# A fused perceiver layer: which weight units are split in two and which stay plain, who makes the low halves, and the order on ScalarE at the end

## The chip, the cores and the metric

One core of one Trainium2 chip runs the whole layer in one launch. The metric is the device time of an execution in microseconds (us), smaller is better. TensorE (PE) multiplies, VectorE (DVE), ScalarE (ACT) and GpSimd (POOL) work on tiles in SBUF and PSUM, and SyncE (SP) issues the loads and stores. Each engine runs its own instructions in order and waits on semaphores.

## The reference, cut to what matters

x is 128 x 512, the context 2048 x 512, all in float32 except the three feed-forward weights (float16). There are 32 query heads in 8 groups of 4, with 8 key and value heads of 128.

```python
x = x + xattn(layernorm(x), ctx)          # softmax(x ctx^T) ctx
# attention: qkv = layernorm(x) @ w_qkv.T, causal softmax over 128 rows, 32 heads
x = x + attn(layernorm(x)) @ w_dense.T    # w_qkv 6144 x 512, w_dense 512 x 4096
h = silu(n @ W_gate.T) * (n @ W_up.T)     # n = layernorm(x), M = 1792
x = x + h @ W_down.T
```

## The kernel before, in words

**Blocks and units.** The work of the first two thirds is cut into 24 blocks of 512 x 512 weights, each of four units (a unit is 128 contraction rows by 512 columns): blocks 0 to 3 are the context, then come k0 q0 v0 q1 k1 q2 v1 q3 d0 q4 d1 q5 d2 q6 d3 q7 d4 d5 d6 d7, where k, v, q are rows of w_qkv and d0 to d7 are eight slices of w_dense. Units are counted through: q7 is units 76 to 79, d4 80 to 83, d5 84 to 87, d6 88 to 91, d7 92 to 95. A *step* is the product of one unit on TensorE (`for step in STEPS`, from unit 16 on).

**Two ways to multiply a unit.** A *plain* (whole) unit is multiplied as float32 straight from the transposed weights (L511, two instructions). A *split* unit is written as high plus low part in fp32r and takes three products: high x high, high x low, low x high (L526 to L528). `whole_units(b)` (L65) says how many of a block's four units are plain: two in k0 and v0, one in every other block, none in the context.

**The pipeline of a unit.** SP loads a block in four parts into one of five raw slots (L339). VectorE transposes each unit (`turns_to`, L888), ScalarE writes the high part (`turned_highs_to`, L754), GpSimd the low part (`lows_to`, L375), TensorE multiplies. In each step VectorE turns units up to 12 ahead, ScalarE makes highs up to 9 ahead, GpSimd lows up to 8 ahead (`ahead`, L309). A plain unit needs only the turn. Turned tiles lie in six slots for plain and six for split units.

**Attention between the products.** For each group g of heads the stages COPY, XPOSE, SCORE, EXP, PROBS, VALUES, OUT are put on steps by hand (`when`, L294 to L303): q6 has SCORE at step 76, EXP 77, PROBS 81, VALUES 83, OUT 86; q7 has COPY at 80, XPOSE 81, SCORE 83, EXP 84, PROBS 87, VALUES 89, OUT 91; q5 has OUT at 78. In a step VectorE first turns units (at step 76 that is unit 88, the first of block d6), then takes the row maxima of a score (L1017), then scales the values (L1026), then writes the low part of the attention output (L1035). ScalarE does in a step COPY (L814), XPOSE (L825), EXP (L829), PROBS (L836), OUT (L842, the high part of the attention output) and last the highs of that step. `aT_full` (L1034) is the plain part of the attention output for the plain units.

**Norms.** VectorE makes mean and variance, adds eps (L907, L944, L1006), GpSimd raises to -1/2 (L358), VectorE scales, TensorE transposes. The norm before the feed-forward has k = 2.

**Row tiles of the context.** For softmax times context, 7 of the 16 row tiles are split by GpSimd (`split_row`, L387 and L389) and cost three fp32r products; the others are plain (L580, two instructions). All of this lies ahead of unit 16's product.

**Feed-forward.** SP loads gate, up and down weights by transposing DMAs (L342 to L344). TensorE runs `gate_up(f)` for f = 0 to 3 (L695), transposes h (L705) and multiplies with the down weights (L716, L718), in the order gate_up(0), gate_up(1), transpose_h(0), gate_up(2), transpose_h(1), down(0), and so on. ScalarE first waits for the down weights, copies seven of their fourteen tiles to float32 (L854), and then does silu(0) (L861), silu(1), the high part of h (L865), and further copies in turn.

Of the kernel before, what the change touches and what calls it, by code (L numbers as in the profile page):

```python
# [13 lines left out]
P = 128  # L14
# [4 lines left out]
TP_BANKS = 3  # L19
WHOLE_SLOTS, TURN_SLOTS = 6, 6  # L20
TURN_LEAD, HIGH_LEAD, LOW_LEAD = 12, 9, 8
REFILL = 12
PREPARED = 12
ATT_SLOTS = 4
WHOLE_MOST, WHOLE_LEAST = 2, 1
LEAD = 3
WARM_UP, WARM_NORM, WARM_LAST = 7, 6, 9
CTX_SLOTS, SPLIT_ROWS = 6, 7
EPS = 1e-5
# [12 lines left out]
def perceiver_layer_kernel(nc: bass.Bass, x, ctx_in, w_qkv, w_dense, w_gate, w_up, w_down, out):  # L42
# [22 lines left out]
    def whole_units(b):  # L65
        kind, i = BLOCKS[b]
        if kind == "ctx":
            return 0
        return WHOLE_MOST if kind in "kv" and i == 0 else WHOLE_LEAST

    whole = [u % TB < whole_units(u // TB) for u in range(NU)]
    is_ctx = [u < NC for u in range(NU)]
    n_turned = [u - NC for u in range(NU)]
    n_split = [sum(not w for w in whole[:u]) for u in range(NU)]
    n_low = [n - NC for n in n_split]
    n_whole = [sum(whole[:u]) for u in range(NU)]
    whole_list = [u for u in range(NU) if whole[u]]
# [5 lines left out]
    with ExitStack() as ctx:  # L83
# [16 lines left out]
        xT_lo = sb("xT_lo", [P, TB, P], F32R)  # L100
        xT_full = sb("xT_full", [P, 2, P])
        kT = sb("kT", [P, KVH, P])
# [5 lines left out]
        o_sb = sb("o_sb", [P, G * P])  # L108
        aT_full = sb("aT_full", [P, ATT_SLOTS, WHOLE_MOST, P])
        aT_hi = sb("aT_hi", [P, ATT_SLOTS, TB - WHOLE_LEAST, P], F32R)  # L110
        aT_lo = sb("aT_lo", [P, ATT_SLOTS, TB - WHOLE_LEAST, P], F32R)
        warm = sb("warm", [P, BW], BF16)
# [8 lines left out]
        rstd = sb("rstd", [P, 3])  # L121
        var_eps = sb("var_eps", [P, 3])
        minus_half = sb("minus_half", [P, 1])
# [17 lines left out]
        def wt_slot(n):  # L141
# [4 lines left out]
        spare = [t[:].rearrange("p a h t -> p (a h t)") for t in (aT_hi, aT_lo)]  # L146
        row_hi, row_lo = ([w[:, n, :] for n in range(CTX_SLOTS, WT_SLOTS)] + [t[:, 0:BW]]
                          for w, t in zip((wt_hi, wt_lo), spare))
        p_hi, p_lo = ([t[:, (n + 1) * BW:(n + 2) * BW] for n in range(2)] for t in spare)
        assert len(row_hi) == SPLIT_ROWS and ATT_SLOTS * (TB - WHOLE_LEAST) * P >= 3 * BW  # L150

# [59 lines left out]
        turned_hi_ready = sem("turned_hi_ready")  # L211
        turned_lo_ready = sem("turned_lo_ready")
        unit_used = sem("unit_used")
        dense_half = sem("dense_half")
# [51 lines left out]
        def wait_unit_ready(eng, u):  # L266
            if is_ctx[u]:
                eng.wait_ge(lo_ready, u + 1)
            elif whole[u]:
                eng.wait_ge(unit_turned, n_turned[u] + 1)  # L270
            else:
                eng.wait_ge(turned_lo_ready, n_low[u] + 1)

# [6 lines left out]
        def wait_turned_free(eng, u):  # L280

            if whole[u] and n_whole[u] >= WHOLE_SLOTS:
                eng.wait_ge(unit_used, whole_list[n_whole[u] - WHOLE_SLOTS] + 1)
            elif not whole[u] and n_low[u] >= TURN_SLOTS:
                eng.wait_ge(turned_lo_ready, n_low[u] - TURN_SLOTS + 1)

# [67 lines left out]
        def _(pool):  # L354

            def inverse_root(k):
                pool.wait_ge(var_ready, k + 1)
                nc.gpsimd.tensor_tensor(rstd[:, k:k + 1], var_eps[:, k:k + 1], minus_half[:],  # L358
                                        ALU.pow).then_inc(rstd_ready, 1)
# [11 lines left out]
            def lows_to(n):  # L371
                for u in range(done[0], min(n, NU)):
                    if not whole[u]:
                        pool.wait_ge(turned_hi_ready, n_low[u] + 1)
                        nc.gpsimd.tensor_tensor(wt_lo[:, wt_slot(n_split[u]), :],  # L375
                                                turned(u),
                                                wt_hi[:, wt_slot(n_split[u]), :].bitcast(F32),
                                                ALU.subtract).then_inc(turned_lo_ready, 1)
                done[0] = max(done[0], min(n, NU))
# [14 lines left out]
            for r in range(TB):  # L394
                split_row(r)
            inverse_root(0)
            for r in range(TB, SPLIT_ROWS):
                split_row(r)
            lows_to(NC + PREPARED)
            inverse_root(1)  # L400
            for step in STEPS:
                lows_to(ahead(step, LOW_LEAD))
            inverse_root(2)

# [327 lines left out]
        def _(act):  # L732
# [53 lines left out]
            for b in range(NCTX - 1):  # L786
# [9 lines left out]
            act.wait_ge(normT_ready, 3)  # L796
            nc.scalar.activation(xT_full[:].rearrange("p c t -> p (c t)"), norm_bank[1][0][:, 0:2 * P],
                                 ACT.Copy).then_inc(normT_full_ready, 1)
# [49 lines left out]

            act.wait_ge(down_landed, 16)
            act.wait_ge(unit_used, NU)  # L850
# [4 lines left out]

            down_weights(0, 7)
            for f in range(NF + 1):
                if f < NF:
                    n = P * groups[f]
                    act.wait_ge(gate_ready, f + 1)  # L860
                    nc.scalar.activation(silu_sb[f][:, 0:n], gate_bank[f][:, 0:n], ACT.Silu).then_inc(silu_ready, 1)  # L861
                if f >= 1:
                    n = P * groups[f - 1]
# [5 lines left out]
        def _(dve):  # L869
# [22 lines left out]
            def lows_to(n):  # L892
# [5 lines left out]
                done[0] = max(done[0], min(n, NC))  # L898

            def half_stats(k, n, src):  # L900
                nc.vector.bn_stats(stats[:, k, n, :], src[:, n * D // 2:(n + 1) * D // 2]).then_inc(dve_done, 1)
                chain[0] += 1

            def norm(k, src):
                dve.wait_ge(dve_done, chain[0])
                link(nc.vector.bn_aggr(mv[:, k, :], stats[:, k, :, :]))
                nc.vector.tensor_scalar(var_eps[:, k:k + 1], mv[:, k, 1:2], EPS, None, ALU.add).then_inc(var_ready, 1)  # L907
                dve.wait_ge(rstd_ready, k + 1)
# [100 lines left out]

            for step in STEPS:  # L1010
                turns_to(ahead(step, TURN_LEAD))
                for kind, i in due(step, SCORE):
# [73 lines left out]
```

## Time and profile before

| | us |
|---|---|
| median of 3 runs | 156.5 (156.32 to 157.42) |
| the profiled execution's own time | 156.98 |
| span of that execution, first to last instruction | 155.0 |
| TensorE busy | 149.0 (96%) |
| VectorE, ScalarE, GpSimd busy | 101.3, 96.6, 88.6 |

The span is 1.98 us shorter than the execution's own time; the rest lies around it. Times in the trace are us from the span's start. TensorE's matmuls are pipelined and their ends are modelled, so the distance from one start to the next is what a matmul costs, and in the chain of waits a piece is that distance.

### The profile page before, as it was taken

How to read it: one execution, taken by the hardware profiler on the slowest of the kernel's cores; microseconds unless marked ns; L12 is line 12 of the kernel's file. 1: busy time of each engine (PE TensorE's matmuls, PEld its weight loads, DVE VectorE, ACT ScalarE, POOL GpSimd, SP SyncE). 2: the span in 40 equal slices, each digit the busy share in tenths (PEclk: the TensorE clock that was granted, in tenths of full speed). 3: DMA queues.
4: the chain of work that ended last, by engine and by line, in shares of the span. 5: the costliest groups of instructions: out<-in, count | busy, mean ns of one | idle time of the engine just before them, and what ended most of it. 6: DMA issues, size and time to landing. Idle time of an engine off the chain costs nothing.

```text
span 155.0 us, 2551 instructions
## 1 busy us (share of the span) xinstructions
PE 149.0 (96%) x824; PEld 112.2 (72%) x826; DVE 101.3 (65%) x256; ACT 96.6 (62%) x221; POOL 88.6 (57%) x84
## 2 busy tenths in 40 slices
PE   6999999999999999999999999999999998989992
PEld 2888888757566778787777868777687783445992
DVE  0688779984898486687978788796872155014232
ACT  3445559860247896979959598694977101897320
POOL 2399920498137989795987969698697201000000
PEclk9999999999999999999999999999999999999999
DMA  5999999999999999999999999999999999000002
GB/s 135 362 401 327 219 221 220 219 220 222 221 219 221 222 221 221 222 228 221 225 228 225 225 226 221 221 223 223 213 265 222 286 203 267 6 0 0 0 0 68
DMA packets 66445, 31.36 MB, mean 202 GB/s; under 512 B 23040, under 2 KB 64256, under 8 KB 66432
## 3 DMA queue, kind: packets, MB, share of 16 engines
q1 hardware_dynamic: 66288, 30.94, 100.5%
q10 hardware_dynamic: 144, 0.26, 0.6%
q8 instruction: 6, 0.10, 0.3%
q14 instruction: 7, 0.06, 0.2%
HBM read 25.43 MB, written 0.26 MB: 166 GB/s over the span
## 4 chain that ended last, share of the span: by engine, by line
PE 60%; SPq 22%; DMA 9%; ACT 5%; issue 1%; DVE 1%
SPq L339 11%; PE bank L511 7%; DMA ffn_wt<-in_L_ffn_W_down 6%; SPq L342 6%; PE bank L526 6%; PE bank L527 6%; PE bank L528 6%; PE bank L461 5%; SPq L343 5%; PE bank L417 3%; PE bank L695 3%; PE bank L580 3%; ACT wt_hi L854 2%; DMA raw<-in_ctx 2%; PE bank L637 2%; PE bank L593 2%
## 5 line engine op out<-in xcount | busy, mean ns | idle before, releaser
L375 POOL TENSOR_TENSOR wt_lo<-turned_split,wt_hi 128x512 fp32r<-128x512 f32 x58 | 72.9, 1288 | 23.3 <-ACT wt_hi L754 23.1
L754 ACT ACTIVATE wt_hi<-turned_split 128x512 fp32r<-128x512 f32 x58 | 35.0, 622 | 2.3 <-DVE turned_split L888 2.2
L888 DVE STREAM_TRANSPOSE turned_split<-raw 128x512 f32<-128x512 f32 x50 | 32.3, 682 | 0.9 <-POOL wt_lo L375 0.9
L526 PE MATMUL bank<-wt_hi,xT_hi 128*128 128x512 f32 x44 | 22.6, 514 | 0.0
L829 ACT ACTIVATE p_sb<-p_sb,s_negmax 128x128 f32<-128x128 f32 x32 | 12.5, 391 | 8.8 <-DVE s_negmax L1017 8.8
L528 PE MATMUL bank<-wt_hi,xT_lo 128*128 128x512 f32 x44 | 17.4, 394 | 0.0
L527 PE MATMUL bank<-wt_lo,xT_hi 128*128 128x512 f32 x44 | 17.3, 393 | 0.0
L741 ACT ACTIVATE wt_hi<-bank 128x512 fp32r<-128x512 f32 x16 | 9.2, 604 | 10.7 <-PE bank L417 7.1
L511 PE MATMUL bank<-turned_whole,xT_full 128*128 128x512 f32 x28 | 14.1, 595 | 0.1
L888 DVE STREAM_TRANSPOSE turned_whole<-raw 128x512 f32<-128x512 f32 x18 | 12.2, 683 | 0.8 <-DMA raw<-in_L_attn_w_dense 0.8
L695 PE MATMUL bank<-ffn_wt,raw 128*128 128x512 f16 (+1 forms) x64 | 12.6, 352 | 0.0
L895 DVE TENSOR_TENSOR wt_lo<-bank,wt_hi 128x512 fp32r<-128x512 f32 x16 | 10.6, 686 | 3.1 <-ACT wt_hi L741 3.1
L526 PEld LDWEIGHTS bank<-wt_hi,xT_hi 128*128 128x128 f32 x44 | 8.3, 189 | 2.8 <-issue 1.9
L695 PEld LDWEIGHTS bank<-ffn_wt,raw 128*128 128x128 f16 x64 | 6.1, 98 | 5.8 <-issue 0.4
L526 PE MATMUL bank<-wt_hi,aT_hi 128*128 128x512 f32 x21 | 10.2, 484 | 0.0
L527 PEld LDWEIGHTS bank<-wt_lo,xT_hi 128*128 128x128 f32 x44 | 8.4, 190 | 2.4 <-issue 1.9
L1054 DVE TENSOR_TENSOR raw<-bank,raw 128x512 f32<-128x512 f32 (+1 forms) x4 | 2.5, 624 | 11.7 <-ACT raw L861 7.6
L1026 DVE TENSOR_TENSOR o_sb<-bank,s_inv 128x512 f32<-128x512 f32 x8 | 5.5, 692 | 7.0 <-DVE s_inv L1022 3.6
L1017 DVE CUSTOM_DVE_ANT_0 p_sb<-bank,mask 128x128 f32<-128x128 f32 x32 | 7.4, 286 | 3.6 <-PE bank L637 3.6
L528 PEld LDWEIGHTS bank<-wt_hi,xT_lo 128*128 128x128 f32 x44 | 8.3, 188 | 1.9
L654 PEld LDWEIGHTS bank<-v_sb,pT 128*128 128x128 f32 x64 | 8.3, 191 | 1.0 <-issue 0.5
L637 PEld LDWEIGHTS bank<-kT,qT 128*128 128x128 f32 x64 | 8.4, 191 | 0.7
(150 smaller groups left out, 307.7 us busy)
## 6 DMA issues: line engine op xcount, KB each, us to landing
raw<-in_L_attn_w_qkv SPq DMA_DIRECT2D x36, 256.0 KB, 6.7
raw<-in_L_attn_w_dense SPq DMA_DIRECT2D x32, 256.0 KB, 6.8
raw<-in_ctx SPq DMA_DIRECT2D x3, 1024.0 KB, 9.2
ffn_wt<-in_L_attn_w_qkv SPq DMA_DIRECT2D x12, 256.0 KB, 7.7
raw<-in_ctx SPq DMA_DIRECT2D x4, 256.0 KB, 4.1
x_sb<-in_x ACTq DMA_DIRECT2D x1, 256.0 KB, 3.9
out<-raw SPq DMA_DIRECT2D x2, 128.0 KB, 1.8
ffn_wt<-in_L_ffn_W_gate SPq DMA_TRANSPOSE x1, 13.1
```

The costliest lines, as they stand in the source:

```text
L339: sp.dma_start(part, quadrant_src(kind, i, q)).then_inc(raw_landed[slot], 16)
L375: nc.gpsimd.tensor_tensor(wt_lo[:, wt_slot(n_split[u]), :], turned(u), wt_hi[:, wt_slot(n_split[u]), :].bitcast(F32), ALU.subtract).then_i ...
L511: nc.tensor.matmul(dst[:], full, turned(u), start=first, stop=False).then_inc(unit_used, 1)
L526: nc.tensor.matmul(dst[:], hi, w_hi, start=first, stop=False)
L527: nc.tensor.matmul(dst[:], hi, w_lo, start=False, stop=False)
L528: nc.tensor.matmul(dst[:], lo, w_hi, start=False, stop=final).then_inc(unit_used, 1)
L637: mm = nc.tensor.matmul(scores[:, s], qT[:, s], kT[:, g, :], start=True, stop=True)
L695: mm = nc.tensor.matmul(dst[:, 0:n], part[:, c, :], w[:, c, BW * f:BW * f + n], start=(part is x3T_hi and c == 0), stop=(part is x3T_lo an ...
L754: nc.scalar.activation(wt_hi[:, wt_slot(n_split[u]), :], turned(u), ACT.Copy).then_inc(turned_hi_ready, 1)
L829: nc.scalar.activation(p_sb[:, h, :], p_sb[:, h, :], ACT.Exp, bias=s_negmax[:, i, h:h + 1], scale=-1.0, accum_out=s_sum[:, i, h:h + 1]).th ...
L888: nc.vector.transpose(turned(u).rearrange("p (j b) -> p j b", b=32), part).then_inc(unit_turned, 1)
L895: nc.vector.tensor_tensor(wt_lo[:, wt_slot(u), :], tp_of[u][:], wt_hi[:, wt_slot(u), :].bitcast(F32), ALU.subtract).then_inc(lo_ready, 1)
```

## The change

- `whole_units` gives 0 for the last three blocks (d5, d6, d7) and 1 for all others, k0 and v0 included (they had 2). So five plain units become split: 17 plain and 63 split ones instead of 22 and 58.
- In d5, d6, d7 VectorE makes the low parts of five of the twelve units: 86, 87, 91, 94, 95, each seven steps ahead of its product, at the head of the step, behind a wait for ScalarE's high (`turned_low`). GpSimd makes the other seven.
- Turned tiles: four slots for plain, eight for split units.
- Eight context row tiles are split instead of seven.
- `xT_full` is one tile wide instead of two. In d5 to d7 `aT_full` isn't written, and `aT_hi`, `aT_lo` are 512 wide instead of 384.
- GpSimd makes ten instead of twelve units' lows ahead of the second norm's root (seven low tiles, as before).
- In the norms with k = 0 and 1 nothing changes on eps. With k = 2 eps is added to one half's statistics ahead of the last half of the dense product, and the variance goes straight to GpSimd: L907 is gone from behind the aggregation.
- ScalarE does silu(0) ahead of the wait for the down weights and their first seven copies.

```diff
-WHOLE_SLOTS, TURN_SLOTS = 6, 6
-TURN_LEAD, HIGH_LEAD, LOW_LEAD = 12, 9, 8
+WHOLE_SLOTS, TURN_SLOTS = 4, 8
+TURN_LEAD, HIGH_LEAD, LOW_LEAD, DVE_LOW_LEAD = 12, 9, 8, 7
-WHOLE_MOST, WHOLE_LEAST = 2, 1
+PLAIN, SPLIT_DENSE = 1, 3
-CTX_SLOTS, SPLIT_ROWS = 6, 7
+CTX_SLOTS, SPLIT_ROWS = 6, 8
...
     def whole_units(b):
-        kind, i = BLOCKS[b]
-        if kind == "ctx":
+        if BLOCKS[b][0] == "ctx" or b >= NB - SPLIT_DENSE:
             return 0
-        return WHOLE_MOST if kind in "kv" and i == 0 else WHOLE_LEAST
+        return PLAIN
...
+    dve_low = [u // TB >= NB - SPLIT_DENSE and (u % TB == TB - 1 or u % TB == TB - 2 and u // TB != NB - 2)
+               for u in range(NU)]
...
-        xT_full = sb("xT_full", [P, 2, P])
+        xT_full = sb("xT_full", [P, PLAIN, P])
...
             elif not whole[u] and n_low[u] >= TURN_SLOTS:
-                eng.wait_ge(turned_lo_ready, n_low[u] - TURN_SLOTS + 1)
+                wait_low(eng, split_units[n_split[u] - TURN_SLOTS])
...
-                    if not whole[u]:
+                    if not whole[u] and not dve_low[u]:
                         pool.wait_ge(turned_hi_ready, n_low[u] + 1)
...
-            lows_to(NC + PREPARED)
-            inverse_root(1)
+            lows_to(NC + PREPARED - 2)
+            inverse_root(1, var_eps[:, 1:2])
...
-            inverse_root(2)
+            inverse_root(2, mv[:, 2, 1:2])
...
-            act.wait_ge(down_landed, 16)
             act.wait_ge(unit_used, NU)
...
-            down_weights(0, 7)
             for f in range(NF + 1):
                 if f < NF:
                     n = P * groups[f]
                     act.wait_ge(gate_ready, f + 1)
                     nc.scalar.activation(silu_sb[f][:, 0:n], gate_bank[f][:, 0:n], ACT.Silu).then_inc(silu_ready, 1)
+                if f == 0:
+                    act.wait_ge(down_landed, 16)
+                    down_weights(0, 7)
...
+            def turned_low(u):
+                dve.wait_ge(turned_hi_ready, n_low[u] + 1)
+                nc.vector.tensor_tensor(wt_lo[:, wt_slot(n_split[u]), :], turned(u),
+                                        wt_hi[:, wt_slot(n_split[u]), :].bitcast(F32),
+                                        ALU.subtract).then_inc(dve_lo_ready, 1)
...
-                link(nc.vector.bn_aggr(mv[:, k, :], stats[:, k, :, :]))
-                nc.vector.tensor_scalar(var_eps[:, k:k + 1], mv[:, k, 1:2], EPS, None, ALU.add).then_inc(var_ready, 1)
+                nc.vector.bn_aggr(mv[:, k, :], stats[:, k, :, :]).then_inc(var_ready, 1)
...
             for step in STEPS:
+                if step + DVE_LOW_LEAD < NU and dve_low[step + DVE_LOW_LEAD]:
+                    turned_low(step + DVE_LOW_LEAD)
                 turns_to(ahead(step, TURN_LEAD))
...
-                    nc.vector.tensor_copy(aT_full[:, a, 0:w].rearrange("p h t -> p (h t)"), aT_out[:, 0:w * P])
+                    if w:
+                        nc.vector.tensor_copy(aT_full[:, a, 0:w].rearrange("p h t -> p (h t)"), aT_out[:, 0:w * P])
...
             half_stats(2, 0, x2_sb)
+            dve.wait_ge(dve_done, chain[0])
+            link(nc.vector.tensor_scalar(stats[:, 2, 0, 2:3], stats[:, 2, 0, 2:3], EPS * D, None, ALU.add))
             dve.wait_ge(unit_used, NU)
```

## Rows read from the trace of the kernel before

**Rows 1.** The page: busy time by engine, granted clock over forty slices.
```profile
PE 149.0 (96%) x824; PEld 112.2 (72%) x826; DVE 101.3 (65%) x256; ACT 96.6 (62%) x221; POOL 88.6 (57%) x84
...
PEclk9999999999999999999999999999999999999999
```
**Rows 2.** The chain of waits in order of time: start, us, engine, tile, line.
```profile
30.62 0.86 PE bank L580 x2
...
52.88 0.86 PE bank L511 x2
53.74 0.23 PE bank L526
```
**Rows 3.** The timeline of SyncE from 92 us: start, us, line, operation, idle.
```profile
91.87 13.20 SPq L339 DMA_DIRECT2D raw<-in_L_attn_w_dense  x11
```
**Rows 4.** The timeline of VectorE, 96 to 117 us (idle before, releaser in brackets).
```profile
106.57 0.71 DVE L888 STREAM_TRANSPOSE turned_whole<-raw 128x512 f32<-128x512 f32 x1 [0.59 <-DMA raw<-in_L_attn_w_dense]
107.20 0.25 DVE L1017 CUSTOM_DVE_ANT_0 p_sb<-bank,mask 128x128 f32<-128x128 f32 x1
...
110.30 0.55 DVE L1035 TENSOR_TENSOR aT_lo<-bank,aT_hi 128x384 fp32r<-128x384 f32 x1
...
114.61 0.29 DVE L1017 CUSTOM_DVE_ANT_0 p_sb<-bank,mask 128x128 f32<-128x128 f32 x1 [0.78 <-PE bank L637]
...
115.67 0.69 DVE L1026 TENSOR_TENSOR o_sb<-bank,s_inv 128x512 f32<-128x512 f32 x1
```
**Rows 5.** The timeline of ScalarE, 107 to 111 us.
```profile
107.50 0.40 ACT L829 ACTIVATE p_sb<-p_sb,s_negmax 128x128 f32<-128x128 f32 x1 [2.23 <-DVE s_negmax L1017]
...
109.06 0.62 ACT L754 ACTIVATE wt_hi<-turned_split 128x512 fp32r<-128x512 f32 x1
109.58 0.47 ACT L842 ACTIVATE aT_hi<-bank 128x384 fp32r<-128x384 f32 x1
109.96 0.62 ACT L754 ACTIVATE wt_hi<-turned_split 128x512 fp32r<-128x512 f32 x1
110.47 0.67 ACT L814 ACTIVATE qk_sb<-bank,rstd 128x512 f32<-128x512 f32 x1
```
**Rows 6.** The timeline of TensorE, 110 to 118 us.
```profile
110.00 1.02 PE L511 MATMUL bank<-turned_whole,aT_full 128*128 128x512 f32 x2
111.20 0.66 PE L461 MATMUL bank<-ident,qk_sb 128*128 128x128 f32 x4 [0.18 <-ACT qk_sb L814]
...
117.56 0.60 PE L461 MATMUL bank<-ident,o_sb 128*128 128x128 f32 x4
```
**Rows 7.** Groups by form, whole span: busy us, mean ns, idle before, releaser.
```profile
L375 POOL TENSOR_TENSOR wt_lo<-turned_split,wt_hi 128x512 fp32r<-128x512 f32 x58 | 72.9, 1288 | 23.3 <-ACT wt_hi L754 23.1
...
L895 DVE TENSOR_TENSOR wt_lo<-bank,wt_hi 128x512 fp32r<-128x512 f32 x16 | 10.6, 686 | 3.1 <-ACT wt_hi L741 3.1
...
L836 ACT ACTIVATE pT<-bank 128x512 f32<-128x512 f32 x8 | 4.8, 599 | 0.3
```
**Rows 8.** The timeline, 127 to 129 us: the norm before the feed-forward.
```profile
127.51 0.42 DVE L1044 TENSOR_TENSOR raw<-raw,bank 128x256 f32<-128x256 f32 x1 [0.34 <-PE bank L561]
...
128.67 0.15 DVE L907 TENSOR_SCALAR var_eps<-mv 128x1 f32<-128x1 f32 x1
128.91 0.55 POOL L358 TENSOR_TENSOR rstd<-var_eps,minus_half 128x1 f32<-128x1 f32 x1 [7.95 <-DVE var_eps L907]
```
**Rows 9.** The timeline of TensorE from 130 us: the first two gate_up.
```profile
130.96 7.07 PE L695 MATMUL bank<-ffn_wt,raw 128*128 128x512 f16 x32
```
**Rows 10.** The chain of waits from 132 us to the third gate_up.
```profile
132.22 3.75 ACT wt_hi L854 x7
...
135.98 1.28 ACT L861
...
138.65 0.66 PE bank L705 x4
139.30 3.45 PE bank L695 x16
```

More of the change, by code:

```diff
@@ L65, in whole_units @@
     def whole_units(b):
-        kind, i = BLOCKS[b]
-        if kind == "ctx":
+        if BLOCKS[b][0] == "ctx" or b >= NB - SPLIT_DENSE:
             return 0
-        return WHOLE_MOST if kind in "kv" and i == 0 else WHOLE_LEAST
+        return PLAIN
     whole = [u % TB < whole_units(u // TB) for u in range(NU)]
+    dve_low = [u // TB >= NB - SPLIT_DENSE and (u % TB == TB - 1 or u % TB == TB - 2 and u // TB != NB - 2)
+               for u in range(NU)]
+    n_dve_low = [sum(dve_low[:u]) for u in range(NU)]
     is_ctx = [u < NC for u in range(NU)]
@@ L75, in perceiver_layer_kernel @@
     n_low = [n - NC for n in n_split]
+    n_pool_low = [n - d for n, d in zip(n_low, n_dve_low)]
     n_whole = [sum(whole[:u]) for u in range(NU)]
@@ L108, in perceiver_layer_kernel @@
         o_sb = sb("o_sb", [P, G * P])
-        aT_full = sb("aT_full", [P, ATT_SLOTS, WHOLE_MOST, P])
-        aT_hi = sb("aT_hi", [P, ATT_SLOTS, TB - WHOLE_LEAST, P], F32R)
-        aT_lo = sb("aT_lo", [P, ATT_SLOTS, TB - WHOLE_LEAST, P], F32R)
+        aT_full = sb("aT_full", [P, ATT_SLOTS, PLAIN, P])
+        aT_hi = sb("aT_hi", [P, ATT_SLOTS, TB, P], F32R)
+        aT_lo = sb("aT_lo", [P, ATT_SLOTS, TB, P], F32R)
         warm = sb("warm", [P, BW], BF16)
@@ L121, in perceiver_layer_kernel @@
         rstd = sb("rstd", [P, 3])
-        var_eps = sb("var_eps", [P, 3])
+        var_eps = sb("var_eps", [P, 2])
         minus_half = sb("minus_half", [P, 1])
@@ L146, in perceiver_layer_kernel @@
         spare = [t[:].rearrange("p a h t -> p (a h t)") for t in (aT_hi, aT_lo)]
-        row_hi, row_lo = ([w[:, n, :] for n in range(CTX_SLOTS, WT_SLOTS)] + [t[:, 0:BW]]
+        row_hi, row_lo = ([w[:, n, :] for n in range(CTX_SLOTS, WT_SLOTS)] + [t[:, n * BW:(n + 1) * BW] for n in range(2)]
                           for w, t in zip((wt_hi, wt_lo), spare))
-        p_hi, p_lo = ([t[:, (n + 1) * BW:(n + 2) * BW] for n in range(2)] for t in spare)
-        assert len(row_hi) == SPLIT_ROWS and ATT_SLOTS * (TB - WHOLE_LEAST) * P >= 3 * BW
+        p_hi, p_lo = ([t[:, n * BW:(n + 1) * BW] for n in (2, 3)] for t in spare)
+        assert len(row_hi) == SPLIT_ROWS and ATT_SLOTS * TB * P >= 4 * BW
         def split_tiles(b):
@@ L212, in perceiver_layer_kernel @@
         turned_lo_ready = sem("turned_lo_ready")
+        dve_lo_ready = sem("dve_lo_ready")
         unit_used = sem("unit_used")
@@ L271, in wait_unit_ready, with wait_low @@
             else:
-                eng.wait_ge(turned_lo_ready, n_low[u] + 1)
+                wait_low(eng, u)
+        def wait_low(eng, u):
+            if dve_low[u]:
+                eng.wait_ge(dve_lo_ready, n_dve_low[u] + 1)
+            else:
+                eng.wait_ge(turned_lo_ready, n_pool_low[u] + 1)
         def turned(u):
@@ L354, in _, with inverse_root @@
         def _(pool):
-            def inverse_root(k):
+            def inverse_root(k, var):
                 pool.wait_ge(var_ready, k + 1)
-                nc.gpsimd.tensor_tensor(rstd[:, k:k + 1], var_eps[:, k:k + 1], minus_half[:],
+                nc.gpsimd.tensor_tensor(rstd[:, k:k + 1], var, minus_half[:],
                                         ALU.pow).then_inc(rstd_ready, 1)
@@ L395, in _ @@
                 split_row(r)
-            inverse_root(0)
+            inverse_root(0, var_eps[:, 0:1])
             for r in range(TB, SPLIT_ROWS):
                 split_row(r)
-            lows_to(NC + PREPARED)
-            inverse_root(1)
+            lows_to(NC + PREPARED - 2)
+            inverse_root(1, var_eps[:, 1:2])
             for step in STEPS:
                 lows_to(ahead(step, LOW_LEAD))
-            inverse_root(2)
+            inverse_root(2, mv[:, 2, 1:2])
         @block.tensor
@@ L796, in _ @@
             act.wait_ge(normT_ready, 3)
-            nc.scalar.activation(xT_full[:].rearrange("p c t -> p (c t)"), norm_bank[1][0][:, 0:2 * P],
+            nc.scalar.activation(xT_full[:].rearrange("p c t -> p (c t)"), norm_bank[1][0][:, 0:PLAIN * P],
                                  ACT.Copy).then_inc(normT_full_ready, 1)
```

## The prediction

> **What bounds the kernel now.** The page comes first. TensorE is busy for 149.0 of 155.0 us at full granted clock [rows 1], and the list of waits has no wait of TensorE for a low part that GpSimd makes, so at first sight each cycle taken from TensorE shortens the kernel. Two views qualify that.
>
> The timeline of SyncE shows eleven issues of 256 KB back to back in 13.20 us, 1.20 us each, with no wait between them [rows 3]. The weight stream runs at its own pace and takes no notice of TensorE. Near its end something does wait for it: VectorE wants to turn unit 88 (d6's first) and stands idle 0.59 us until the block has landed; it starts at 106.57 [rows 4]. In the code that turn comes, in step 76, ahead of the row maxima of q6's scores, which therefore start at 107.20 [rows 4]. ScalarE waits 2.23 us for them and starts its exponentials at 107.50 [rows 5]. From there it runs without a gap: four exponentials, a high at 109.06, the attention output's high at 109.58, a high at 109.96, and only at 110.47 the copy of q7's projection [rows 5]. TensorE needs that copy for its transposes. It begins its last product before them at 110.00; that plain unit costs 0.86 us [rows 2], so it would be free at 110.86, and it transposes at 111.20 [rows 6]: 0.34 us of waiting. So at step 81 TensorE is held by a chain that begins with a landing, not by its own work. Before that point time saved on TensorE only lengthens this wait; after it TensorE is again the limit up to the feed-forward.
>
> The chain of waits shows the last place: ScalarE starts copying down weights at 132.22, when they have landed, takes 3.75 us for seven tiles, loads a table in 1.28 us, does silu(0), and TensorE transposes h at 138.65 [rows 10]. TensorE had finished the 32 matmuls before at about 137.86: they start at 130.96 [rows 9] and sixteen of them cost 3.45 us [rows 10], 6.9 us in all. It loses 0.79 us there.
>
> **The change part by part.**
>
> *Split for plain.* A plain unit costs 0.86 us of TensorE, a split one three products of 0.23, 0.69 to 0.70 [rows 2]: 0.16 us less for each. Of the five units, k0's and v0's lie ahead of step 81, those of d5 and d6 behind it (0.32 us together), d7's in the last block. The eighth row tile goes from 0.86 us for a plain one [rows 2] to 0.69: 0.16 us, also ahead of step 81. The narrower `xT_full` saves some 0.1 us on ScalarE in front of k0. So 0.16 + 0.16 + 0.16 + 0.1 = 0.6 us are gained before the held point, and I count them at nothing: TensorE comes 0.6 us earlier to a wait that ends with the landing.
>
> *What moves the held point.* Unit 88 is plain before, so ScalarE has no high to make in step 79. Now it has one, and in its order it stands between 109.96 and the copy of q7 in step 80. It costs 0.51 us, as from 109.96 to 110.47 [rows 5]. The high of the attention output in step 78 belongs to d5 and becomes 512 wide: 599 ns [rows 7] for 0.47 [rows 5], 0.12 us. Both are on the chain; the extra high of unit 84 falls into the 2.23 us in which ScalarE waits [rows 5] and costs nothing. TensorE's transposes of q7 therefore start at 111.20 + 0.63 = 111.83: **+0.63 us**. Its wait there grows from 0.34 to 0.34 + 0.6 + 0.63, about 1.6 us.
>
> *From there to the end of the dense product.* d5 and d6 give back **-0.32**. d7 saves 0.16 on TensorE but waits for an attention high that is 0.12 wider: **-0.04**.
>
> *Lows on VectorE.* No row shows VectorE subtracting two SBUF tiles. The nearest are its own low from PSUM, 686 ns [rows 7], and GpSimd's low from the same tiles, 1288 ns [rows 7]; I take 0.64, the first at its pace, as the work is VectorE's. Below nothing it can't go as a whole, since GpSimd isn't waited for: it idles 23.3 us for ScalarE's highs [rows 7]. Units 86 and 87 come ahead of q7's row maxima, for which VectorE now idles 0.78 us until TensorE has the scores [rows 4]. TensorE brings them 0.63 later, so 1.41 us are free, against 2 x 0.64, a low part of the attention output 0.14 wider (0.55 at 384 columns, 0.69 at 512 [rows 4, 7]) and 0.12 later: 1.54. The maxima come 0.13 us late. Behind them is the reciprocal of q6's sums and then o_sb of q6, from 115.67 to 116.36 [rows 4], which TensorE transposes at 117.56 [rows 6]: 1.2 us in hand, less 0.16 for d5's faster unit. So the five lows cost **0**. At 1.29 each the two would be 1.3 us later and TensorE would wait about 0.4 us.
>
> On this the Trainium skill has a rule that speaks against the change (page "SBUF — State Buffer", section "Who interferes with whom"): a VectorE instruction with two SBUF inputs and a GpSimd instruction that reads SBUF share a read interface, and the second to start stands until the first is done. No run here shows it yet. By the rule the sum would be that of the second rival below.
>
> *GpSimd's and the slots' part.* An eighth row tile is a cast and a subtraction more on GpSimd early, where it then waits for highs; two early units move behind the root; the slots are repartitioned. These have the same answer, 0, covered by GpSimd's idle time [rows 7].
>
> *The last norm.* The added eps instruction on half the statistics stands where VectorE idles 0.34 us for TensorE [rows 8]; it is as long as the one removed, 0.15, plus its link. The removed one takes its step, 128.67 to 128.91 [rows 8], off the path: **-0.24**.
>
> *silu first.* The table load and silu(0) need only gate_up's first half, so they come about three us earlier, and TensorE goes on from 137.86: **-0.79**. The copies now follow silu(0). If ten of them, at 3.75 / 7 = 0.54 each [rows 10], start about 133.6, silu(1) stands at about 139, as before, and TensorE wants its h at about 141.8; the cover is some 1.4 us. If the table load came behind the wait for the gate, its 1.28 us would still be covered.
>
> **Sum**: +0.63 - 0.32 - 0.04 - 0.24 - 0.79 = **-0.76 us**. Against the profiled execution, 156.98, that is 156.2. That execution lies 0.48 above the median 156.5, so for the median 155.7 us, 0.5% less.
>
> **The rivals.**
>
> *The held point isn't one.* Then all that TensorE saves counts: 0.6 before step 81, 0.32, 0.04, 0.24, 0.79, and no +0.63: -2.0 us, 154.5. For it: TensorE is busy 96% [rows 1], and 0.34 us is a short wait. Against it: VectorE's 0.59 idle for the landing stands in its order ahead of the maxima, and ScalarE's order is written out. It holds if the landing of d6 or ScalarE's chain came 1.2 us earlier. In between, an unchanged held point (no +0.63), is 155.1.
>
> *VectorE's lows block against GpSimd's, the case that ends slower.* Place: units 86 and 87, while GpSimd makes 88 and 89. If each stands a full GpSimd low, 1.29 [rows 7], VectorE is 2.6 us later; with the 0.13 the maxima are 2.7 late, and 1.0 is in hand, so TensorE waits 1.6 us for o_sb of q6: -0.76 + 1.6 = +0.9, 157.4. From 0.76 us of waiting on it decides the sign. For it: GpSimd has work about then. Against: it has the fewest lows just there (only two of d5's), and one collision of 1.29 costs 0.4 at most, 156.1. This is the rule named above as a mechanism of this kernel; half collisions lie between.
>
> *silu first only moves the wait.* If silu(1) behind ten copies came over 1.4 us late, the 0.79 would return at transpose_h(1): sum 0, 156.5. It takes a later landing of the down weights than 132.2 [rows 10] by over 2 us, or slower copies; nothing in the profile says so.
>
> **How the numbers follow.** The forecast 0.55, the held point not binding (or bound less) 0.22, blocking lows 0.15 (a third of it at the full price), silu's wait moved 0.05, others 0.03. The likeliest's own range is 155.2 to 156.3. To hold eight in ten with both signs it goes from the first rival's 154.3 (0.2 under its sum) to 157.0, leaving out the full blocking. A measurement of this kernel tells about 1%, 1.6 us, from no change. Faster by over that (below 154.9) is the first rival's -2.0 and hardly more: 0.24. Slower by over that (above 158.1) is only a blocking worse than priced: 0.04. The rest, 0.72, is within.
>
> **What the profile would show.** Held point: VectorE's turn of unit 88 again at about 106.6 behind the landing, ScalarE's two highs in a row before the copy of q7, TensorE idle 1.6 us before the transposes at about 111.8; if TensorE isn't idle there, the first rival is right. Lows: five instructions of about 0.65 us on VectorE; a mean over 1.0, or GpSimd's 1288 ns grown, speaks for blocking. Norm: 0.24 us less from the aggregation to the root. Tail: silu(0) ahead of the copies and transpose_h(0) straight behind gate_up(1), without the gap of 0.79. A granted clock under 1.00 after the longer wait at step 81 would make all of it wrong, as would a weight stream that lands elsewhere than 106.5.

## The result and the profile after

The changed kernel takes 155.66 us in the median of 22 runs, the kernel before, timed beside it, 156.31. The ratio is 0.9939, 95% interval 0.9917 to 0.9962: 0.6% or 0.95 us faster, under the 1% that a single measurement tells, but clear in 22 runs. Ratios are taken from fast runs alone, so they differ a little from those of the medians, which lie 0.65 us apart here. The forecast was 155.7. The profiled execution took 155.91 us with a span of 154.1.

The page of the kernel after (busy time by engine, granted clock):

```profile
span 154.1 us, 2579 instructions
PE 147.6 (96%) x831; PEld 112.4 (73%) x833; DVE 104.5 (68%) x258; ACT 98.6 (64%) x225; POOL 90.8 (59%) x86
...
PEclk9999999999999999999999999999999999999999
```

Against [rows 1] TensorE is busy 1.4 us less and VectorE 3.2 us more. The granted clock is 1.00 throughout.

The timeline of VectorE after, 106 to 118 us:

```profile
106.42 0.71 DVE L903 STREAM_TRANSPOSE turned_split<-raw 128x512 f32<-128x512 f32 x1 [0.84 <-DMA raw<-in_L_attn_w_dense]
107.05 0.25 DVE L1039 CUSTOM_DVE_ANT_0 p_sb<-bank,mask 128x128 f32<-128x128 f32 x1
...
110.66 0.68 DVE L917 TENSOR_TENSOR wt_lo<-turned_split,wt_hi 128x512 fp32r<-128x512 f32 x1
111.25 0.70 DVE L903 STREAM_TRANSPOSE turned_split<-raw 128x512 f32<-128x512 f32 x1
111.88 1.14 DVE L917 TENSOR_TENSOR wt_lo<-turned_split,wt_hi 128x512 fp32r<-128x512 f32 x1
...
115.35 0.25 DVE L1039 CUSTOM_DVE_ANT_0 p_sb<-bank,mask 128x128 f32<-128x128 f32 x1
...
116.37 0.69 DVE L1048 TENSOR_TENSOR o_sb<-bank,s_inv 128x512 f32<-128x512 f32 x1
```

The timeline of ScalarE after, 108 to 112 us:

```profile
108.92 0.62 ACT L768 ACTIVATE wt_hi<-turned_split 128x512 fp32r<-128x512 f32 x1
109.44 0.57 ACT L856 ACTIVATE aT_hi<-bank 128x512 fp32r<-128x512 f32 x1
109.92 1.14 ACT L768 ACTIVATE wt_hi<-turned_split 128x512 fp32r<-128x512 f32 x2
110.95 0.67 ACT L828 ACTIVATE qk_sb<-bank,rstd 128x512 f32<-128x512 f32 x1
```

The timeline of TensorE after, the same place and the transposes of q6's output:

```profile
109.60 1.02 PE L525 MATMUL bank<-turned_whole,aT_full 128*128 128x512 f32 x2
111.68 0.66 PE L475 MATMUL bank<-ident,qk_sb 128*128 128x128 f32 x4 [1.06 <-ACT qk_sb L828]
...
117.85 0.60 PE L475 MATMUL bank<-ident,o_sb 128*128 128x128 f32 x4
```

These are the rows of the prediction's held point, the place where TensorE has to wait for a chain of other engines. VectorE stands idle 0.84 us for the landing of d6 (0.59 in the kernel before [rows 4]). ScalarE makes two highs in a row where it made one [rows 5], then the copy. TensorE begins unit 80 at 109.60, is free 0.86 us later, at 110.46, and waits until 111.68: 1.22 us instead of 0.34 [rows 6]. (The idle time in brackets is counted from a modelled end and is shorter; waits of TensorE in the text are from the start of unit 80 plus 0.86.)

The timeline after, from the last half of the dense product to the feed-forward (all engines):

```profile
127.30 0.15 DVE L1068 TENSOR_SCALAR stats<-stats 128x1 f32<-128x1 f32 x1
...
127.61 0.42 DVE L1070 TENSOR_TENSOR raw<-raw,bank 128x256 f32<-128x256 f32 x1 [0.16 <-PE bank L575]
...
128.82 0.55 POOL L371 TENSOR_TENSOR rstd<-mv,minus_half 128x1 f32<-128x1 f32 x1 [9.63 <-DVE mv L927]
...
130.88 7.07 PE L709 MATMUL bank<-ffn_wt,raw 128*128 128x512 f16 x32
132.84 1.28 ACT L873 ACT_TABLE_LOAD   x1 [1.79 <-PE bank L709]
134.14 0.60 ACT L873 ACTIVATE raw<-bank 128x512 f32<-128x512 f32 x1
134.63 5.29 ACT L867 ACTIVATE wt_hi<-ffn_wt 128x512 fp32r<-128x512 f16 x10
...
137.78 0.60 PE L719 MATMUL bank<-ident,raw 128*128 128x128 f32 x4
```

silu(0) now runs ahead of the copies, and the transposes of h follow the 32 matmuls without the gap of [rows 9, 10].

### The profile page after: what moved, and what is told of

It reads as the page before. It is cut to its first block, busy times and chain, and to the rows that moved or that the text cites. A ratio compares the mean times of both kernels' runs of the same rounds, so it can differ in the third digit from the quotient of the medians.

```text
span 154.1 us, 2579 instructions
## 1 busy us (share of the span) xinstructions
PE 147.6 (96%) x831; PEld 112.4 (73%) x833; DVE 104.5 (68%) x258; ACT 98.6 (64%) x225; POOL 90.8 (59%) x86
## 3 DMA queue, kind: packets, MB, share of 16 engines
q1 hardware_dynamic: 66288, 30.94, 99.5%
## 4 chain that ended last, share of the span: by engine, by line
PE 82%; issue 7%; DMA 4%; ACT 3%; POOL 1%; SPq 1%; DVE 1%; POOLq 0%
PE bank L525 9%; PE bank L540 9%; PE bank L542 9%; PE bank L541 9%; PE bank L709 8%; PE bank L475 8%; PE bank L651 5%; PE bank L668 4%; DMA raw<-in_ctx 4%; PE bank L431 3%; PE bank L591 2%; PE bank L607 2%; PE bank L594 2%; PE bank L732 2%; PE bank L730 2%
## 5 line engine op out<-in xcount | busy, mean ns | idle before, releaser
L768 ACT ACTIVATE wt_hi<-turned_split 128x512 fp32r<-128x512 f32 x63 | 37.4, 621 | 2.3 <-DVE turned_split L903 2.3
L903 DVE STREAM_TRANSPOSE turned_split<-raw 128x512 f32<-128x512 f32 x54 | 34.4, 680 | 0.8 <-DMA raw<-in_L_attn_w_dense 0.8
L540 PE MATMUL bank<-wt_hi,xT_hi 128*128 128x512 f32 x45 | 23.4, 520 | 0.0
L903 DVE STREAM_TRANSPOSE turned_whole<-raw 128x512 f32<-128x512 f32 x14 | 9.7, 693 | 3.9 <-DMA raw<-in_L_attn_w_qkv 2.1
L525 PE MATMUL bank<-turned_whole,xT_full 128*128 128x512 f32 x24 | 12.3, 596 | 0.0
L542 PE MATMUL bank<-wt_hi,aT_lo 128*128 128x512 f32 x23 | 9.1, 393 | 0.0
L541 PE MATMUL bank<-wt_lo,aT_hi 128*128 128x512 f32 x23 | 9.0, 393 | 0.0
```

Of the source, the lines that this page charges most:

```text
L525: nc.tensor.matmul(dst[:], full, turned(u), start=first, stop=False).then_inc(unit_used, 1)
L540: nc.tensor.matmul(dst[:], hi, w_hi, start=first, stop=False)
L541: nc.tensor.matmul(dst[:], hi, w_lo, start=False, stop=False)
L542: nc.tensor.matmul(dst[:], lo, w_hi, start=False, stop=final).then_inc(unit_used, 1)
L768: nc.scalar.activation(wt_hi[:, wt_slot(n_split[u]), :], turned(u), ACT.Copy).then_inc(turned_hi_ready, 1)
L903: nc.vector.transpose(turned(u).rearrange("p (j b) -> p j b", b=32), part).then_inc(unit_turned, 1)
```

## The experiments

Three numbers are followed through the traces. **M to T**: from the first row maximum of q6 on VectorE to TensorE's transposes of q7 (in the kernel before 107.20 to 111.20: 4.00 us). **Turn 88**: when VectorE starts the turn of unit 88, which can't begin before d6 has landed. **Feed-forward**: from the first gate_up, and from the first copy of down weights, to the transposes of h (in the kernel before 130.96 and 132.22 to 138.65: 7.69 and 6.43 us). Where a ratio is given, it is to the kernel before, timed beside.

One caution for M to T. Where the maxima begin about when TensorE has the scores, and TensorE then hardly waits, it is 4.16 to 4.18 us (e1, e3, e4, e6, e8, e9, e10). That is TensorE's own way from the scores to the transposes, so a shorter chain on ScalarE would not show in it.

**e1: the last blocks as before, all else changed.**

```diff
-PLAIN, SPLIT_DENSE = 1, 3
+PLAIN, SPLIT_DENSE = 1, 0
```

> The changed kernel with the last three blocks as before: one plain unit each, no low on VectorE; all the rest of the change stays. Theory of the held point: ScalarE has no high of unit 88 ahead of the copy of q7 and a narrower attention high, so TensorE's transposes of q7 start 0.63 us earlier, at about 111.05, and the plain units of d5 to d7 cost 0.36 more behind it: 0.27 us faster than the changed kernel, ratio to before about 0.992. Rival, all that TensorE saves counts: three plain units more cost 0.48 us, ratio about 0.997. The second rival (lows on VectorE block) would also gain here, but in o_sb of q6 and not at the copy of q7.

Measured: 0.9911 (0.9872 to 0.9950). The timelines of VectorE and TensorE in e1:

```profile
107.11 0.29 DVE L1039 CUSTOM_DVE_ANT_0 p_sb<-bank,mask 128x128 f32<-128x128 f32 x1
...
111.29 0.66 PE L475 MATMUL bank<-ident,qk_sb 128*128 128x128 f32 x4
```

M to T is 4.18 us; TensorE comes late in this execution (unit 80 at 110.30, free at 111.16) and hardly waits. The time lies at the theory's 0.992; the rival's 0.997 is outside. Against the changed kernel's 0.9939 the intervals overlap, so the runs don't tell whether the extra splits of d5 to d7 gain or lose.

**e2: the early part alone, in the kernel before.** Its edit is e1's with the old last norm (left out here) and the old order of silu:

```diff
+            act.wait_ge(down_landed, 16)
+            down_weights(0, 7)
             for f in range(NF + 1):
...
-                if f == 0:
-                    act.wait_ge(down_landed, 16)
-                    down_weights(0, 7)
```

> The kernel before with the early part alone: one plain unit in k0 and v0, eight row tiles split, the new slots; the last dense blocks, the norm and the order of silu as before. Theory of the held point: TensorE comes 0.4 to 0.6 us earlier to step 81, waits that much longer for the copy of q7 (0.8 to 0.9 instead of 0.34 us), and the time stays: ratio 1.000, transposes of q7 at about 111.1. Rival, all that TensorE saves counts: 0.5 to 0.6 us faster, ratio 0.9965.

Measured: 0.9931 (0.9887 to 0.9975); the medians of all runs, 156.32 and 156.96, are 0.4% apart. The timelines of VectorE, of TensorE, and of all engines at the feed-forward, in e2:

```profile
106.94 0.71 DVE L902 STREAM_TRANSPOSE turned_whole<-raw 128x512 f32<-128x512 f32 x1 [1.15 <-DMA raw<-in_L_attn_w_dense]
...
111.57 0.66 PE L475 MATMUL bank<-ident,qk_sb 128*128 128x128 f32 x4 [1.12 <-ACT qk_sb L828]
...
131.32 7.07 PE L709 MATMUL bank<-ffn_wt,raw 128*128 128x512 f16 x32
132.00 3.75 ACT L867 ACTIVATE wt_hi<-ffn_wt 128x512 fp32r<-128x512 f16 x7 [0.50 <-DMA ffn_wt<-in_L_ffn_W_down]
...
138.44 0.66 PE L719 MATMUL bank<-ident,raw 128*128 128x128 f32 x4
```

The trace is the theory's: VectorE waits 1.15 us for the landing, TensorE is free at 110.29 and waits 1.28 us for the copy, M to T is 3.99. At the feed-forward too: 6.44 us from the first copy to the transposes of h, as in the kernel before. In this execution nothing that TensorE saved early reached the end. But the time says 0.25 to 1.1% faster: the theory's 1.000 lies outside, and the rival's 0.9965, by which all that TensorE saves counts, lies inside. In time this was a miss.

**e3: silu first alone, in the kernel before.**

```diff
-            act.wait_ge(down_landed, 16)
             act.wait_ge(unit_used, NU)
...
-            down_weights(0, 7)
...
+                if f == 0:
+                    act.wait_ge(down_landed, 16)
+                    down_weights(0, 7)
```

> The kernel before with silu(0) ahead of the copies of the down weights, nothing else. Theory: transpose_h(0) stands straight behind the 32 matmuls, 0.79 us earlier, and nothing later waits: 0.8 us faster, ratio 0.995. Rival, the wait moves: silu(1) behind ten copies comes late, transpose_h(1) waits 0.8 us, ratio 1.000.

Measured: 0.9978 (0.9948 to 1.0008), which holds the theory's 0.995 at its edge and the rival's 1.000. The timeline of TensorE tells them apart:

```profile
130.68 7.07 PE L695 MATMUL bank<-ffn_wt,raw 128*128 128x512 f16 x32
...
137.59 0.60 PE L705 MATMUL bank<-ident,raw 128*128 128x128 f32 x4
```

From the first gate_up to the transposes of h there are 6.91 us instead of 7.69, and transpose_h(1) follows 3.89 us later, no later than the 3.94 of the kernel before. Here turn 88 was at 105.83, 0.74 us earlier than in [rows 4], and TensorE waited only 0.13 us at step 81.

**e4: the high of unit 88 behind the copy of q7.**

```diff
-                turned_highs_to(ahead(step, HIGH_LEAD))
+                held = step + 1 == when[("q", NQ - 1), COPY]
+                turned_highs_to(ahead(step, HIGH_LEAD - held))
```

> The changed kernel with one thing moved: in step 79 ScalarE makes highs up to 8 units ahead instead of 9, so that the high of unit 88 comes behind the copy of q7 and not ahead of it. Theory of the held point: the copy and TensorE's transposes of q7 come 0.51 us earlier, at about 111.17, and the end with them: ratio to before about 0.990. Rival, all that TensorE saves counts and step 81 isn't what sets the end: 0, ratio 0.994.

Measured: 0.9959 (0.9925 to 0.9993). The theory's 0.990 lies outside, the rival's 0.994 inside: in time this was a miss. The timelines of VectorE and of TensorE in e4:

```profile
106.43 0.28 DVE L1040 CUSTOM_DVE_ANT_0 p_sb<-bank,mask 128x128 f32<-128x128 f32 x1
...
111.27 1.70 DVE L918 TENSOR_TENSOR wt_lo<-turned_split,wt_hi 128x512 fp32r<-128x512 f32 x1
...
110.59 0.66 PE L475 MATMUL bank<-ident,qk_sb 128*128 128x128 f32 x4
...
116.54 0.39 PE L542 MATMUL bank<-wt_hi,aT_lo 128*128 128x512 f32 x1
117.07 0.66 PE L475 MATMUL bank<-ident,o_sb 128*128 128x128 f32 x4
```

M to T falls from 4.63 to 4.16 us, and TensorE waits 0.13 instead of 1.22 (0.62 of that is the earlier start of the maxima). So the extra high is on that chain. But the trace also shows where the gain goes. VectorE's low of unit 87 takes 1.70 us here instead of 1.14. VectorE then has no idle time up to o_sb of q6, which is ready at 117.01, and TensorE transposes it 0.53 us after the start of the product before, where the changed kernel needs 0.24 (117.61 to 117.85). From the transposes of q7 to the last half's addition there are 16.57 us (to 127.16) instead of 15.93: what was won at step 81 is lost behind it.

**e5: the maxima ahead of the turns.**

```diff
-                turns_to(ahead(step, TURN_LEAD))
                 for kind, i in due(step, SCORE):
...
+                turns_to(ahead(step, TURN_LEAD))
```

> The changed kernel with VectorE taking a score's row maxima ahead of the turns of the same step, so that the landing of d6 no longer stands in front of q6's maxima. Theory of the held point: the maxima start when TensorE has the scores, at about 106.4 whatever the landing, the copy of q7 and its transposes come 0.65 us earlier (about 111.0) and the end with them: ratio to before about 0.990, and the time from the landing to the transposes, 5.29 us in the changed kernel, is no longer fixed. Rival, the landing isn't what sets step 81: 0, ratio 0.994.

Measured: 0.9890 (0.9851 to 0.9929), the expected 0.990; the median of six runs is 155.03. The rival's 0.994 is outside. The timelines of VectorE and of TensorE in e5:

```profile
106.08 0.29 DVE L1038 CUSTOM_DVE_ANT_0 p_sb<-bank,mask 128x128 f32<-128x128 f32 x1 [0.83 <-PE bank L651]
...
110.74 0.66 PE L475 MATMUL bank<-ident,qk_sb 128*128 128x128 f32 x4 [0.45 <-ACT qk_sb L828]
```

The maxima wait for TensorE's scores and not for the landing. M to T is 4.66: ScalarE's longer chain stays, and TensorE still waits about 0.6 us. But d6's last part, issued at 98.0, landed 7.0 us later, at 105.0, so in this execution the old order would hardly have held the maxima either. That the new order frees them shows in e9's trace, where d6 landed at 106.7 (issued at 99.5, 7.2 us) and the maxima began at 106.51.

**e6: e4 and e5 together.**

> The changed kernel with both moves: maxima ahead of the turns, and the high of unit 88 behind the copy of q7. Theory of the held point: the two links together are 1.16 us, about the whole wait of 1.22 us that the changed kernel's trace shows at step 81; TensorE transposes q7 straight behind unit 80, at about 110.5: 1.1 us faster than the changed kernel, ratio to before about 0.987. Rival: 0, ratio 0.994.

Measured: 0.9898 (0.9854 to 0.9942). The edit leaves only 0.13 us of waiting at step 81 (unit 80 at 109.28, transposes at 110.27, M to T 4.18), as expected. The time can't be told from e5's; the interval holds both the expected 0.987 and the rival's 0.994. The trace has e4's loss again: unit 87's low takes 1.70 us, and from the transposes of q7 to the last half's addition there are 16.29 us (110.27 to 126.56) instead of e5's 15.94 (110.74 to 126.68).

**e7: all lows on GpSimd.**

```diff
-    dve_low = [u // TB >= NB - SPLIT_DENSE and (u % TB == TB - 1 or u % TB == TB - 2 and u // TB != NB - 2)
+    dve_low = [False and u // TB >= NB - SPLIT_DENSE and (u % TB == TB - 1 or u % TB == TB - 2 and u // TB != NB - 2)
```

> The changed kernel with all twelve lows of d5 to d7 on GpSimd, none on VectorE. Theory: no product waits for a low (GpSimd's last low would end near 123, the last block begins at 124.4), so the time stays: ratio to before 0.994, five lows less on VectorE, GpSimd's mean back from 1299 to about 1288 ns. Rival, the lows on VectorE cost what they wait (one of them took 1.14 instead of 0.68 us): up to 0.4 us faster, 0.991. Rival, GpSimd gets late: slower, products of d6 or d7 wait for lows, 1.000 or more.

Measured: 0.9933 (0.9895 to 0.9970), the changed kernel's 0.994. The groups by form, of the changed kernel (two lines) and then of e7:

```profile
L388 POOL TENSOR_TENSOR wt_lo<-turned_split,wt_hi 128x512 fp32r<-128x512 f32 x58 | 73.3, 1299 | 19.4 <-ACT wt_hi L768 19.1
L917 DVE TENSOR_TENSOR wt_lo<-turned_split,wt_hi 128x512 fp32r<-128x512 f32 x5 | 3.8, 773 | 0.0
```
```profile
L388 POOL TENSOR_TENSOR wt_lo<-turned_split,wt_hi 128x512 fp32r<-128x512 f32 x63 | 79.0, 1285 | 15.8 <-ACT wt_hi L768 15.7
```

GpSimd with all 63 lows still idles 15.8 us for ScalarE's highs. In time, no gain and no cost of making five of them on VectorE shows. The timelines of VectorE and TensorE in e7:

```profile
105.95 0.29 DVE L1039 CUSTOM_DVE_ANT_0 p_sb<-bank,mask 128x128 f32<-128x128 f32 x1 [0.22 <-PE bank L651]
...
110.60 0.66 PE L475 MATMUL bank<-ident,qk_sb 128*128 128x128 f32 x4 [0.45 <-ACT qk_sb L828]
```

d6 landed early here (at 104.0; turn 88 at 105.03), the maxima began with the scores, and M to T was 4.65.

**e8: the maxima ahead of the turns, in the kernel before** (the edit of e5).

> The kernel before with the maxima ahead of the turns and nothing else. Theory of the held point: TensorE's wait of 0.34 us at step 81 ends (transposes of q7 at about 110.9), 0.3 us faster, ratio 0.998. Rival: 1.000, which this measurement can hardly tell apart in time; the trace tells it.

Measured: 0.9994 (0.9958 to 1.0030), which holds the expected 0.998 and the rival's 1.000. M to T is 4.18 (106.59 to 110.77), with 0.13 us of waiting at step 81. The timeline of e8 at the feed-forward, all engines:

```profile
132.20 3.75 ACT L854 ACTIVATE wt_hi<-ffn_wt 128x512 fp32r<-128x512 f16 x7 [1.51 <-DMA ffn_wt<-in_L_ffn_W_down]
...
138.63 0.66 PE L705 MATMUL bank<-ident,raw 128*128 128x128 f32 x4 [1.05 <-DVE raw L1054]
```

From the first copy of down weights to the transposes of h there are 6.43 us again. What was won at step 81 ends here, at the next held point.

**e9: e8 with the early part** (e2's edit and e5's).

> The kernel before with the early part (one plain unit in k0 and v0, eight row tiles split, the new slots) and with the maxima ahead of the turns; the last dense blocks, the norm and silu as before. Theory, refined: the landing of d6 holds step 81 only in executions where it comes late; with the maxima ahead of the turns it never does, and all that TensorE saves early (0.5 us) reaches the end, on top of what the new order alone gives (0 to 0.3 us): ratio to before about 0.995, the transposes of q7 0.4 to 0.5 us ahead of the 110.77 of the kernel with the new order alone, with no wait over 0.2 us ahead of them. Rival, the early part is worth nothing: 0.999, as the new order alone.

Measured: 0.9964 (0.9936 to 0.9992), which holds the expected 0.995 and, at its edge, the rival's 0.999. The timeline of e9 at the feed-forward, all engines:

```profile
130.44 7.07 PE L709 MATMUL bank<-ffn_wt,raw 128*128 128x512 f16 x32
131.62 3.75 ACT L867 ACTIVATE wt_hi<-ffn_wt 128x512 fp32r<-128x512 f16 x7 [1.00 <-DMA ffn_wt<-in_L_ffn_W_down]
...
138.05 0.66 PE L719 MATMUL bank<-ident,raw 128*128 128x128 f32 x4 [0.54 <-DVE raw L1078]
```

There is no wait over 0.2 us at step 81 (M to T 4.18), as expected, but the transposes of q7 stand at 110.69, not 0.4 earlier than e8's 110.77. And 131.62 to 138.05 is 6.43 us once more: in this execution, too, the end hung on the down weights, and it was earlier because they landed earlier. So the time agrees with the expectation, without excluding the rival, and the trace doesn't show its reason.

**e10: e1 with the maxima ahead of the turns.**

> The changed kernel with the last three blocks as before (one plain unit each, no low on VectorE) and the maxima ahead of the turns. Theory: ScalarE's chain from the maxima to the copy of q7 is 0.63 us shorter, so step 81 hardly waits (the changed kernel with the new order alone waits 0.6); behind it 0.36 us more of plain units: about 0.25 us faster than that kernel, ratio to before about 0.9875. Rival, three plain units less on TensorE are worth 0.48 wherever they lie: 0.992.

Measured: 0.9930 (0.9909 to 0.9951). M to T falls from e5's 4.66 to 4.18 (106.46 to 110.64), as expected, but the time holds the rival's 0.992 and not 0.9875: a miss. With the maxima ahead of the turns, no loss by the three extra splits shows; whether they gain isn't settled, as the intervals of e5 and e10 overlap.

**e11 and e12: the kernels after and before once more, one execution each.** They took 156.81 and 161.7 us.

> The changed kernel once more, for another landing of d6. Theory: from the first row maxima of q6 to the transposes of q7 there are again 4.63 us, whatever the landing; if the landing comes before about 105.7, the maxima start with TensorE's scores, near 106.1 to 106.4, and TensorE's wait at step 81 is 0.6 instead of 1.2 us.

> The kernel before once more, for another landing of d6. Theory: from the first row maxima of q6 to the transposes of q7 there are again 4.0 us if the landing is late (after about 106.2), and TensorE waits up to 0.4 us there; with an earlier landing the wait is gone (under 0.15 us) and the transposes stand at about 110.8 to 110.9.

The timelines of VectorE and TensorE, first of e11, then of e12:

```profile
107.35 0.71 DVE L903 STREAM_TRANSPOSE turned_split<-raw 128x512 f32<-128x512 f32 x1 [1.30 <-DMA raw<-in_L_attn_w_dense]
107.99 0.25 DVE L1039 CUSTOM_DVE_ANT_0 p_sb<-bank,mask 128x128 f32<-128x128 f32 x1
...
112.61 0.66 PE L475 MATMUL bank<-ident,qk_sb 128*128 128x128 f32 x4 [1.90 <-ACT qk_sb L828]
```
```profile
111.57 0.25 DVE L1017 CUSTOM_DVE_ANT_0 p_sb<-bank,mask 128x128 f32<-128x128 f32 x1
...
115.57 0.66 PE L461 MATMUL bank<-ident,qk_sb 128*128 128x128 f32 x4 [1.25 <-ACT qk_sb L814]
```

M to T is 4.62 and 4.00, as in the first traces (4.63 and 4.00). In e11 turn 88 is 0.93 us later than in the first trace after, TensorE is hardly later at unit 80 (109.69 against 109.60), and the transposes come 0.93 later. e12's span is 159.9 us, 5 us over that of the first trace before, so only distances within it are used. It keeps M to T with turn 88 at 110.94, over 4 us late; d6's last part was issued at 103.7 and took 7.2 us to land. (The profile puts this idle time down to a product of TensorE that the turn has no need of; the landing ends at the same time.) TensorE waited longer than expected, about 1.4 us instead of up to 0.4.

## Why the prediction was right, and where not

**The sum, term by term.** From the traces before and after:

| term | forecast | measured |
|---|---|---|
| held point: M to T | +0.63 | 4.00 to 4.63: +0.63; the transposes +0.48, as d6 landed 0.15 earlier |
| d5, d6, d7, to the last half's addition | -0.36 | 111.20 to 127.51, 111.68 to 127.61: 16.31 to 15.93, -0.38 |
| last norm, addition to first gate_up | -0.24 | 3.45 to 3.27: -0.18 |
| silu first, gate_up to transposes of h | -0.79 | 7.69 to 6.90: -0.79 |
| span | -0.76 | 155.0 to 154.1: -0.9 |

The traces are one execution of each kernel. That the time came out at 155.66, so near the forecast of 155.7, is in part luck: the forecast started from a median of three runs, 156.5, and the kernel before measured 156.31 in 22. The better test is the difference: -0.76 us lies well inside the measured interval of about -0.6 to -1.3.

The mechanism of the first term is shown in the traces: the two links are there (two highs in 1.03 us instead of one in 0.51, the attention high in 0.48 instead of 0.38), and where e4 and e1 take one or both away, M to T falls to 4.16 and 4.18, which is TensorE's own way. What the term is worth in time is not confirmed: e4 shows no gain over the changed kernel, and its trace says why, and e5's 0.9890 against 0.9939 comes from another set of runs, with intervals that overlap by 0.0012.

**The first rival, the held point isn't one,** is refuted as a whole. Its -2.0 us would be a ratio of 0.987, outside the measured interval. And M to T is 4.63, 4.62, 4.66 and 4.65 in all four traces with the split high ahead of the copy (the changed kernel, e11, e5, e7), with turn 88 anywhere from 105.03 to 107.35; TensorE waits in each, 0.60 to 2.06 us. But only in two of them does the chain begin with the landing. In e5 and e7 it begins with TensorE's own scores, and there what TensorE saves ahead of them does reach the transposes of q7.

**Counting the early savings at nothing** was too strict. It holds where d6 lands too late for the turn to be done before the scores are there, as in the traces before, after, e2, e11 and e12. In e7 d6 landed at 104.0, over two microseconds earlier than in the trace after, and the maxima began with the scores. The landing moves from one execution to the next (103.3 in e6 to 107.3 in e11, e12 aside); the prediction took one execution's landing for all. e2's time, too, speaks for some worth of the early part. Its size was also less than the 0.6 us forecast: unit 80 starts at 109.60 instead of 110.00, 0.40 us earlier, in these two executions.

**The 0.79 of silu isn't a fixed amount.** The prediction added it to the other terms as if the terms were independent. In the old order the transposes of h come 6.43 or 6.44 us after the first copy of down weights in the kernel before, e2, e8 and e9, while the distance from the first gate_up is 7.69, 7.12, 8.12 and 7.61. With silu first it is 6.90 or 6.91 from the first gate_up in every kernel. So in these executions the kernel before has a second held point, on the landing of the down weights, and what it costs TensorE depends on when TensorE arrives there: 0.79 us in the trace before, 0.21 in e2, 1.21 in e8, nothing in e12, where TensorE was so late that the gate set the transposes (6.91 us). For the whole change the sum is right all the same: once silu is first, the other terms reach the end in full. But silu first brings more than its 0.79: it is what lets a gain ahead of it reach the end. In e8 a shorter way to the feed-forward ended at that point.

**What stays open**: e2's time. Both held points stand in its trace, yet it measured 0.25 to 1.1% faster than before. The early part may work through executions whose stream lies otherwise; e3, e5, e6 and e7 landed d6 early, but no trace of e2's kernel does. Nor do the times of e6, e8 and e9 settle their questions alone: the differences are as small as the intervals.

**The lows on VectorE.** Cost 0 was right for the changed kernel (e7), the price not quite: 0.68 us where GpSimd's reads weren't in the way, against 0.64 forecast. Of the second rival the mechanism is real and the price was too high. In the trace after, unit 87's low takes 1.14 us. It starts at 111.88 and ends at 113.02. The timeline of GpSimd after, 108 to 121 us, and its second low alone:

```profile
111.13 5.55 POOL L388 TENSOR_TENSOR wt_lo<-turned_split,wt_hi 128x512 fp32r<-128x512 f32 x4 [1.78 <-ACT wt_hi L768]
...
112.44 1.75 POOL L388 TENSOR_TENSOR wt_lo<-turned_split,wt_hi 128x512 fp32r<-128x512 f32 x1
```

Four lows take 5.55 us, where at 1288 ns each [rows 7] they would take 5.15. The trace fits this reading: VectorE stands until GpSimd's running low is done, near 112.5, then works until 113.02 while GpSimd's next one stands; that one took 1.75 us. In e4 and e6 VectorE's low of unit 87 took 1.70. This agrees with the rule of the Trainium skill (page "SBUF — State Buffer", section "Who interferes with whom") that of a VectorE instruction with two SBUF inputs and a GpSimd instruction that reads SBUF the second stands until the first is done. Only one of the five lows met it at full weight, 0.46 us. q7's maxima began at 115.35 and o_sb of q6 was ready at 117.06, 0.8 us ahead of the transposes at 117.85, so TensorE didn't wait for it. That reserve came in part from TensorE's own wait at step 81. In e4 and e6, where TensorE waits only 0.13 us there, the same low takes 1.70 us and TensorE does wait for o_sb, about 0.3 us: the rival's place and mechanism, at a smaller price.

**The table load** came behind the wait for the gate, at 132.84 and not ahead of it; it was covered, as the prediction held ready: silu(0) ended at 134.74, TensorE wanted h at 137.78.

**The fastest by its ratio** is e5, the changed kernel with the maxima ahead of the turns: 155.03 us in six runs, 0.9890. It is clearly faster than the kernel before; against the changed kernel the intervals overlap a little, and the two weren't timed side by side.

## What to carry to other kernels

A busy TensorE doesn't say that its time counts everywhere: look for the few places where it waits for a chain of other engines, and price what the change puts on that chain. Read when a transfer lands from several executions and not from one. Where an in-order engine has a wait for a landing ahead of work that another engine needs, try the other order. Of two waits in a row on the same stream the later one hides what is won at the earlier, so take the later away first. And before shortening a wait, ask which engine has been using it as a reserve: in e4 it was VectorE.

## What the runs showed of the hardware

- VectorE's subtraction of two 128x512 SBUF tiles takes 0.68 us; begun while a GpSimd low ran it took 1.13 to 1.70 (after, e4, e5, e6, e11), and the GpSimd low behind it 1.73 to 1.75 instead of 1.29.
- With the same order of loads d6 landed at times more than 3 us apart in different executions: at 104.0 in e7 and 107.3 in e11; in one kernel, at 106.4 (after) and 107.3 (e11).
- A wait of 1.22 us on TensorE left its granted clock at 1.00 (after).
